# Reordering the unrolled and looped parts of a fused attention and mixture-of-experts kernel: splits of the experts' weights moved, their scale spread elsewhere, queries first in the head, counts ahead of the last ranks

### Which function is being tuned?

```python
# x (2,2048,512), ctx (2,128,512); E=512, H=16 heads of d=32
def attn(query, ctx):
    q = query @ Wq.T + bq; k = ctx @ Wk.T + bk; v = ctx @ Wv.T + bv
    att = einsum('bhsd,bhtd->bhst', q, k) / sqrt(d)
    att = where(pad_mask == 0, -1e9, att)
    att = where(subsq_mask == 0, -1e9, att)
    return einsum('bhst,bhtd->bhsd', softmax(att), v)

def ffn(x):
    shared = (silu(x @ shared_gate) * (x @ shared_up)) @ shared_down
    probs = softmax(x @ router)                      # 8 experts
    topk_probs, topk_idx = top_k(probs, 2)
    coef = sum(one_hot(topk_idx, 8) * topk_probs[..., None], axis=2)
    expert_out = einsum('etd,edh->eth', silu(gate) * up, experts_down)
    return einsum('eth,te->th', expert_out, coef) + shared

x = x + tanh(g_xattn) * attn(layernorm(x), ctx)
x = x + tanh(g_ffn) * ffn(layernorm(x))
```

### What was edited?

- In the loop, DVE's split of a chunk (`split_low`) moves from between its third and fourth group of score maxima to ahead of the third; ACT's (`split_high`) moves from behind the first exponentials and the router's to ahead of the second copy of turned probabilities.
- The third spreading of maxima uses the upper half of a bank that is otherwise empty then, and each step of it moves about one iteration earlier or to another place in it.
- In iterations up to 8, ACT writes the queries back ahead of the last two groups of exponentials. The shared weights' splits on ACT move by one place or iteration, and scales and values on DVE are divided over iterations.
- The experts' counts are summed by two matmuls (`seen` and the last tile's `chosen`) ahead of the last tile's ranks, and DVE's plan is divided in two, with steps of the shared expert between and around them.

```diff
@@ -358,8 +358,8 @@
 
 
         SPREAD_IT = HEAD1 - 3
-        SPREAD_AT = 256
-        PEAK_BANK = {1: G_BANK, 2: U_BANK, 3: P_BANK}
+        SPREAD_AT = P
+        PEAK_BANK, PEAK_AT = {1: G_BANK, 2: U_BANK, 3: U_BANK}, {1: 0, 2: 0, 3: 2 * P}
         SHARED_IT = 3
         LAST = LV
         J27, J29, J31, J30 = N27 // 2, N29 // 2, N31 // 2, NT // 2
@@ -684,6 +685,16 @@
                         sc = score[u][:, k * HG * T:(k + 1) * HG * T]
                         a.activation(sc, sc, ACT.Exp).then_inc(exp_done, 1)
 
+                def queries_back():
+                    n, j, u = tile(J, v, LQ)
+                    if live(n, NT):
+                        act.wait_ge(q_done, n + 1)
+                        need(act, s_done, group(n - 2, EC - 1))
+                        for c in range(EC):
+                            last = a.activation(q_t[u][:, c * P:(c + 1) * P], bank[0][:, c * P:(c + 1) * P], ACT.Identity,
+                                                scale=w_back[:, 0:1], bias=bq_s[:, c:c + 1])
+                        last.then_inc(q_ready, 1)
+
                 n, j, u = tile(J, v, LD)
                 if live(n, NT) and u == 1:
                     act.wait_ge(f_h_ready, j + 1)
@@ -698,6 +709,10 @@
                     act.wait_ge(ln1_norm, n + 1)
                     need(act, xt_done, n - 1)
                     a.activation(xn[u], x_in[u], ACT.Identity, scale=norm[u][:, 1:2], bias=norm[u][:, 2:3]).then_inc(xn_ready, 1)
+                if isinstance(J, int):
+                    midway(SPAN1 * J + v)
+                else:
+                    split_high(SPAN1 * J + v - HEAD1)
                 take_probs(1)
                 n, j, u = tile(J, v, LQ)
                 if live(n, NT):
@@ -710,10 +725,6 @@
                     act.wait_ge(logit_shift, n + 1)
                     need(act, r_idx_done, n)
                     a.activation(r_exp, bank[1][:, 0:NX], ACT.Exp, scale=w_back[:, 4:5], bias=logit_neg, accum_out=r_sum).then_inc(r_exp_done, 1)
-                if isinstance(J, int):
-                    midway(SPAN1 * J + v)
-                else:
-                    split_high(SPAN1 * J + v - HEAD1)
                 exponent(1)
                 take_probs(2)
                 n, j, u = tile(J, v, LX2)
@@ -731,6 +742,9 @@
                     act.wait_ge(fu_done, j + 1)
                     need(act, f_h_lo_done, j)
                     a.activation(s_t, bank[G_BANK][:, :], ACT.Tanh, scale=half_back[:, :]).then_inc(f_act_ready, 1)
+                early = isinstance(J, int) and SPAN1 * J + v <= SHARED_IT + 5
+                if early:
+                    queries_back()
                 exponent(2)
                 n, j, u = tile(J, v, LS)
                 if live(n, NT):
@@ -739,14 +753,8 @@
                         sc = score[u][:, h * T:(h + 1) * T]
                         last = a.activation(sc, sc, ACT.Exp, bias=peaks_neg[:, h - H + HG:h - H + HG + 1])
                     last.then_inc(exp_done, 1)
-                n, j, u = tile(J, v, LQ)
-                if live(n, NT):
-                    act.wait_ge(q_done, n + 1)
-                    need(act, s_done, group(n - 2, EC - 1))
-                    for c in range(EC):
-                        last = a.activation(q_t[u][:, c * P:(c + 1) * P], bank[0][:, c * P:(c + 1) * P], ACT.Identity,
-                                            scale=w_back[:, 0:1], bias=bq_s[:, c:c + 1])
-                    last.then_inc(q_ready, 1)
+                if not early:
+                    queries_back()
 
             def load_expert(i):
                 act.dma_start(raw(i), expert_src(i)).then_inc(expert_in[expert_group(i)], 16)
@@ -767,9 +775,6 @@
                     act.wait_ge(prep_lo, 1)
                     for i in (6, 7):
                         load_expert(i)
-                if it == SHARED_IT + 2:
-                    act.wait_ge(scale_set, 3)
-                    a.activation(shared_halves(0)[0], slot(0), ACT.Copy, scale=w_scale[:, 5:6]).then_inc(prep_hi, 1)
                 if it == 11:
                     act.wait_ge(peak_step, 3 + DOWN_CHUNKS)
                     for i in range(2, 6):
@@ -783,11 +788,14 @@
 
             def midway(it):
                 if it == SHARED_IT + 3:
+                    act.wait_ge(scale_set, 3)
+                    a.activation(shared_halves(0)[0], slot(0), ACT.Copy, scale=w_scale[:, 5:6]).then_inc(prep_hi, 1)
+                if it == SHARED_IT + 4:
                     a.activation(shared_halves(1)[0], slot(1), ACT.Copy, scale=w_scale[:, 5:6]).then_inc(prep_hi, 1)
-                if it == SHARED_IT + 4:
+                if it == SHARED_IT + 5:
                     act.wait_ge(scale_set, 4)
                     a.activation(swd[:, 0, :], sd_raw, ACT.Copy, scale=w_scale[:, 3:4]).then_inc(prep_hi, 1)
-                if it == SHARED_IT + 5:
+                if it == SHARED_IT + 6:
                     act.wait_ge(prep_hi, SDOWN_HI + 1)
                     a.activation(swd[:, 2, :], swd[:, 0, :], ACT.Copy, scale=1.0 / LO_UP).then_inc(prep_hi, 1)
 
@@ -915,7 +923,7 @@
             def top_peaks(k):
 
                 dve.wait_ge(peak_moved, 2 * k - 1)
-                d.tensor_reduce(peak_top[:, :], bank[PEAK_BANK[k]][:, 0:P], AX.X, ALU.max).then_inc(scale_step, 1)
+                d.tensor_reduce(peak_top[:, :], bank[PEAK_BANK[k]][:, PEAK_AT[k]:PEAK_AT[k] + P], AX.X, ALU.max).then_inc(scale_step, 1)
                 scales[0] += 1
                 dve.wait_ge(scale_step, scales[0])
                 d.tensor_scalar(peak_diag[:, :], ident[:, :], peak_top[:, :], None, ALU.mult).then_inc(diag_ready, 1)
@@ -923,7 +931,8 @@
             def all_peaks(k):
 
                 dve.wait_ge(peak_moved, 2 * k)
-                d.tensor_copy(peak_all[:, :], bank[PEAK_BANK[k]][:, SPREAD_AT:SPREAD_AT + SPREAD_COLS]).then_inc(peak_read, 1)
+                at = PEAK_AT[k] + SPREAD_AT
+                d.tensor_copy(peak_all[:, :], bank[PEAK_BANK[k]][:, at:at + SPREAD_COLS]).then_inc(peak_read, 1)
                 dve.wait_ge(peak_read, k)
 
             def scale_of(i, col, least=TINY):
@@ -955,13 +964,15 @@
                 dve.wait_ge(prep_hi, 1)
                 d.scalar_tensor_tensor(wq[:, 1, :], wq_raw, w_scale[:, 0:1], wq[:, 0, :], ALU.mult, ALU.subtract).then_inc(prep_lo, 1)
 
-            def keys_and_values():
+            def key_rows():
                 dve.wait_ge(small_in, 96)
                 dve.wait_ge(kv_mm, 1)
                 for c in range(EC):
                     last = d.tensor_scalar(k_t[:, c], bank[K_BANK + c][:, 0:B * T].rearrange("p (b t) -> p b t", b=B),
                                            bk_s[:, c:c + 1], float(D) ** -0.5, ALU.add, ALU.mult)
                 last.then_inc(kv_set, 1)
+
+            def value_rows():
                 dve.wait_ge(kv_mm, 2)
                 for b in range(B):
                     last = d.tensor_tensor(vaug[:, b, :, 0:D], bank[6 + b][:, :].rearrange("p (h d) -> p h d", h=H),
@@ -1040,12 +1051,12 @@
                 normalise(0, LV)
                 if isinstance(J, int):
                     midway(SPAN1 * J + v)
+                else:
+                    split_low(SPAN1 * J + v - HEAD1)
                 maxima(2)
                 if live(n5, NT):
                     dve.wait_ge(x1_ready, n5 + 1)
                     d.bn_stats(stats2[u5], x1[u5]).then_inc(ln2_stats, 1)
-                if not isinstance(J, int):
-                    split_low(SPAN1 * J + v - HEAD1)
                 maxima(EC - 1)
                 n, j, u = tile(J, v, LS)
                 if live(n, NT):
@@ -1086,9 +1097,8 @@
                     dve.wait_ge(x2t_hi_ready, n + 1)
                     d.scalar_tensor_tensor(x2t[u][:, E:2 * E], bank[1][:, :], X_SCALE, x2t[u][:, 0:E], ALU.mult, ALU.subtract).then_inc(x2t_ready, 1)
                 if isinstance(J, int) and SPAN1 * J + v == EXPERT_IT + 1:
-                    top_peaks(3)
-                if isinstance(J, int) and SPAN1 * J + v == EXPERT_IT + 2:
                     all_peaks(3)
+                    scale_of(1, 16, SMALL)
                 if live(n0, NT):
                     dve.wait_ge(x_here[u0], 16 * (j0 + 1))
                     d.bn_stats(stats[u0], x_in[u0]).then_inc(ln1_stats, 1)
@@ -1139,20 +1149,22 @@
                     dve.wait_ge(shared_in[0], 16)
                     largest(1, slot(0))
                 if it == 2:
-                    keys_and_values()
+                    key_rows()
+                if it == 3:
+                    value_rows()
                 if it == SHARED_IT + 1:
                     top_peaks(2)
                 if it == SHARED_IT + 2:
                     all_peaks(2)
                     scale_of(5, 21, SMALL)
+                if it == SHARED_IT + 3:
                     scale_of(3, 3, SMALL)
                     d.tensor_scalar(h_scale[:, :], w_scale[:, 5:6], 2.0 ** -32, None, ALU.mult)
                     d.tensor_scalar(half_back[:, :], w_back[:, 5:6], 0.5, None, ALU.mult)
```

(49 more changed lines are left out.)

### What does the profiler show before the change?

The page is one execution under the profiler, slowest core; times in us unless marked ns, Lnnn a source line. Parts: engine busy times, 40 slices in busy tenths (PEclk is TensorE's granted clock), DMA queues, the critical chain, the costliest instruction groups (busy, mean ns, idle before and its releaser), DMA issues.

```text
span 1057.0 us, 30597 instructions
## 1 busy us (share of the span) xinstructions
PE 996.2 (94%) x10160; PEld 765.7 (72%) x10161; DVE 771.2 (73%) x2796; ACT 501.7 (47%) x1011; POOL 426.7 (40%) x604
## 2 busy tenths in 40 slices
PE   5889999999999999999998899999999999989994
PEld 4688899999988988889887445555555555668872
DVE  4567899999987788888778776666666666546555
ACT  2456665665555666666553444444444444311110
POOL 4334545645555635454544422212212121056553
PEclk9787999999999999999999999999999999999997
DMA  9532346233322233124224433333333334269987
GB/s 367 227 118 93 98 149 240 97 107 115 115 84 65 86 112 113 43 81 142 92 84 164 140 118 112 111 117 119 118 111 117 112 119 139 81 186 331 304 298 246
DMA packets 78507, 149.81 MB, mean 142 GB/s; under 512 B 19856, under 2 KB 25104, under 8 KB 75600
## 3 DMA queue, kind: packets, MB, share of 16 engines
q1 hardware_dynamic: 46512, 67.58, 19.4%
q0 software_dynamic: 12848, 35.93, 11.5%
q10 hardware_dynamic: 19056, 45.10, 11.1%
HBM read 93.51 MB, written 55.05 MB: 141 GB/s over the span
## 4 chain that ended last, share of the span: by engine, by line
PE 74%; DVE 9%; issue 7%; POOL 3%; DMA 3%; ACT 3%; SPq 0%; DVEq 0%; POOLq 0%; ACTq 0%
PE bank L1450 11%; PE bank L1458 9%; PE bank L1460 9%; PE bank L1459 9%; PE bank L1558 8%; PE bank L1534 5%; PE bank L1508 4%; PE bank L1510 4%; PE bank L1509 4%; PE bank L1573 2%; PE bank L1574 2%; PE bank L1575 2%; PE bank L1518 2%; DVE arena L982 2%; PE bank L1520 2%
## 5 line engine op out<-in xcount | busy, mean ns | idle before, releaser
L1450 PE MATMUL bank<-ident,arena 128*128 128x128 f32 (+1 forms) x1336 | 178.4, 269 | 2.6 <-DVE arena L1359 1.7
L1508 PE MATMUL bank<-arena,weights 128*128 128x128 f16 x1024 | 176.9, 220 | 3.1 <-DMA arena<-normed_transposed 2.7
L1510 PE MATMUL bank<-arena,weights 128*128 128x128 f16 x1024 | 176.5, 220 | 0.0
L1509 PE MATMUL bank<-arena,weights 128*128 128x128 f16 x1024 | 176.5, 220 | 0.0
L629 POOL DMA_INDIRECT arena<-normed_rows,arena x71 | 70.9, 998 | 241.9 <-PE bank L1450 229.7
L1450 PEld LDWEIGHTS bank<-ident,arena 128*128 128x128 f32 (+1 forms) x1336 | 143.0, 141 | 23.5 <-issue 3.6
L586 POOL TENSOR_TENSOR arena<-arena 128x512 f32<-128x512 f32 x96 | 101.0, 1052 | 121.7 <-DVE arena L982 121.3
L1558 PE MATMUL bank<-arena 128*128 128x33 f32 x1024 | 136.8, 279 | 10.1 <-ACT arena L678 9.9
L1558 PEld LDWEIGHTS bank<-arena 128*128 128x128 f32 x1024 | 130.8, 199 | 17.3 <-ACT arena L678 14.7
L982 DVE CUSTOM_DVE_ANT_0 arena<-bank,arena 128x128 f32<-128x128 f32 x512 | 116.9, 284 | 25.4 <-PE bank L1534 25.2
L678 ACT ACTIVATE arena<-bank 128x512 f32<-128x512 f32 x128 | 75.9, 593 | 105.7 <-PE bank L1450 105.4
(11 more groups left out here) (239 smaller groups left out, 2258.7 us busy)
## 6 DMA issues: line engine op xcount, KB each, us to landing
expert_rows<-arena ACTq DMA_DIRECT2D x71, 256.0 KB, 2.2
arena<-in_x SPq DMA_DIRECT2D x64, 256.0 KB, 3.0
x_rows<-arena SPq DMA_DIRECT2D x49, 256.0 KB, 2.7
arena<-x_rows SPq DMA_DIRECT2D x45, 256.0 KB, 3.5
weights<-in_w_gu ACTq DMA_DIRECT2D x8, 1024.0 KB, 7.5
normed_rows<-arena SPq DMA_DIRECT2D x32, 256.0 KB
out<-weights ACTq DMA_DIRECT2D x32, 256.0 KB, 4.9
weights<-in_w_down ACTq DMA_DIRECT2D x4, 1024.0 KB, 13.6
```

The source lines that it names most:

```text
L1450: last = t.transpose(dst[:, c * P:(c + 1) * P], src[:, c * P:(c + 1) * P], (ident16 if src.dtype == F16 else ident)[:, :])
L1508: t.matmul(at, shared(c, part, 0, dc), x_hi_c, start=(c == 0), stop=False)
L1509: t.matmul(at, shared(c, part, 0, dc), x_lo_c, start=False, stop=False)
L1510: last = t.matmul(at, shared(c, part, 1, dc), x_hi_c, start=False, stop=(c == EC - 1))
```

### How long did it take before?

| | |
|---|---|
| time, median of 3 runs | 1056.21 us (1053.5 to 1057.26) |
| the profiled execution's own time | 1058.76 us |
| its span in the trace | 1057.0 us |
| PE busy | 996.2 us (94%) |
| DVE busy | 771.2 us (73%) |
| ACT busy | 501.7 us (47%) |
| POOL busy | 426.7 us (40%) |
| chain that ended last: PE, DVE, issue, POOL, ACT | 74%, 9%, 7%, 3%, 3% |

### What happened to the run time?

Run time went up by 0.8%.

The changed kernel takes 1064.38 us (median of 10 runs, 1061.37 to 1066.36), the kernel before 1055.78 us (10 runs, 1053.5 to 1057.41). The ratio is 1.008 with a 95% interval of 1.0067 to 1.0093: slower by 8.6 us, where 13 us of gain were forecast.

The account below looks back on a forecast made before the run. PE was taken as the bound before the loop, with the splits costing 11.6 us over the loop's four turns. Gains of 8 (loop), 1 (scale), 2 (head) and 2 (plan) made 13 us: 1056 to 1043 us, range 1035 to 1053.

Parts of the forecast that it names:

- the queries written back first in the head: In the head: takes four exponentials of 0.99 us off the chain in perhaps two or three iterations, 2 us gained.
- The largest term, 8 us from moving the splits in the loop: In the loop: splits moved into idle time of DVE and ACT gain 2 to 2.5 us a turn, about 8 us.
- The other side: Loop: later third maxima make probabilities 2 us late in eight iterations, 16 us lost against 5 gained, 1067 us; slower 0.05.
- The spreading of the scale, 1 us: Ahead of the loop, 300 to 400 us: spreading holds iterations up, about half of PE's 4.0 us idle; 1 us gained.
- The plan, 2 us: Around the plan, PE idle for 6.2 of 40 us: earlier counts and the order give about 2 us.

### Why was the prediction wrong?

**The main cause: the queries written back first in the head.** The prediction took four exponentials, 0.99 us together, off the chain in two or three iterations and counted 2 us of gain. At iteration 4 there is such a gain: the changed kernel is 2.0 us ahead of the same kernel with the queries late. Made alone on the kernel before, the move gave nothing even there. The chain of one iteration was read as if it stood for all. In iterations 2 to 8, the only ones that the move touches, ACT reaches this point before PE has computed the queries and waits 2.08 to 4.28 us for them, and the 1.9 us of exponentials that could have filled that wait now come after it. PE then waits 1.00 us for the probabilities, and behind three such waits the granted clock falls from 2.4 to 1.2 GHz for 10.2, 13.7 and 13.6 us. With this one move taken back the kernel took 1051.7 us in place of 1064.4; made alone on the kernel before, it took 1070.8 us in place of 1056.7; with the shared weights' splits and scales put back instead it stayed at 1066.4 us.

**The step left out: the clock as a part of the sum.** The prediction priced only durations and waits. The waits themselves differ little: between 36 and 131 us PE waits 4.6 us for probabilities before and 6.8 us after, and for queries 2.5 us before and 1.2 us after. What differs is the time at the lower level, 47.7 us against 34.1 us between 44 and 131 us, and 17.1 us with the queries late. The 13.6 us more at half speed are 6.8 us of PE's work, and the changed kernel leaves this part 6.35 us late. The clock's part is shown by a kernel in which 16 useless matmuls in each of four iterations fill one of PE's waits: 1053.7 us in place of 1064.4, with ACT's order as in the changed kernel, 2.9 us less of waits and 23.9 us less at the lower level. The Trainium skill, "TensorE: Matmul & The Clock Gate", section "A second HAM failure mode: psum-queue depth-cycling", tells of a kernel in which short idle times between groups of matmuls, coming often, let the clock swing between its two levels; the trace agrees in these three places, with waits of 1.00 us and falls to 0.50 right behind them. It doesn't in each: in the kernel before a wait of 1.02 us that ends at 103.48 us has no fall behind it. What decides stays open.

**The largest term, 8 us from moving the splits in the loop, came to nothing: a collision with POOL was left out.** DVE did do the split in its idle time, as forecast. But there the split of 2.35 us stood beside POOL's product of masks, which took 2.52 us in place of 0.46 us in three of the eight iterations; the subtraction behind it, the exponentials and the probabilities came late, and PE waited up to 2.24 us for them, 6.7 us in the loop. Behind two of these waits the clock fell for 3.4 us, which at half speed is 1.7 us of PE's work each. The eight looped iterations took 136.1 us, and 135.5 us before. With POOL's subtraction put ahead of the masks (and the queries late) they took 126.3 us, a gain of 9.2 us over the kernel before by the moved splits and POOL's new order together, and the whole kernel 1041.7 us. The row of DVE was read for when DVE is free, and not for who else runs then. The Trainium skill, "SBUF — State Buffer", section "Who interferes with whom", says that a DVE instruction with two inputs in SBUF contends with a GpSimd (POOL) instruction that reads SBUF, and that the contention is an exclusive lock; the split has two such inputs, and the trace agrees: the product ends at 443.93 us, 0.3 us after the split.

**The other side.** The strongest way to a slower kernel was named as late probabilities in the loop, 16 us, by way of the third maxima. Probabilities did come late there, in three of the eight iterations and by POOL's held masks and not by the maxima, and it cost the gain and no more. The prediction had the head as it was in that case. That the loss would come from the head was not seen, and that the 1067 us of that case lie near the measured 1064.4 is chance.

**The spreading of the scale, 1 us, was mis-sized.** Iterations 21 and 22 took 32.4 us in place of 36.6, and from iteration 20 to 24 it is 63.6 us in place of 66.7, a gain of 3.1 us. A part is clock again: the kernel before has a stretch of 3.4 us at the lower level there, 1.7 us of PE's work, and the changed one none (0.98 and 1.00 between 300 and 400 us). The prediction had priced only PE's idle time. The moves of the spreading were not made alone.

**The plan, 2 us, gave nothing.** From iteration 33 to the first expert's output it is 81.5 us, against 81.2. PE's wait for the lower half of the shared expert's product went from 3.4 to 2.2 us, and a stretch of low clock (3.4 us; 0.96 between 560 and 600 us, 1.00 before) stands against it. How much the order alone is worth was not isolated.

### What carries over to other kernels?

Before work on an engine is put behind a wait, ask when that wait ends in every iteration that the edit touches, not in the one that lies on the chain: what used to be hidden in that wait then runs after it for its full price. Where PE is nearly full, a wait of 1 us can cost several, since the clock may fall behind it, as it did here in three places and not in another; read the granted clock of each stretch beside the busy time, and count matmul records per us. Idle time of DVE was not free here, as POOL's work in it was on the way to PE: before you fill it, look at what POOL runs then.

### What was not expected of the hardware?

A wait of 1.00 us on PE, in stretches where it was busy for 2.1 to 2.4 us of 3.4 us, was followed by 10.2, 13.7 and 13.6 us at 1.2 GHz, while one of 1.02 us in the kernel before was followed by none. Work without any use, put into one wait of each of four iterations, made the kernel 10.7 us faster. And a POOL instruction of 0.46 us took 2.52 us beside a DVE instruction of 2.35 us, in the middle of a pipeline in which neither engine was the bound.
